# GNN and mixture-of-experts kernel: second expert weights in two slots by block parity

## The edit

The second weights get two slots of their own, chosen by block parity. SyncE loads them next to the first weights, when the expert of block t differs from that of block t-2, after `second(t-2)` is done. The loads in the attention stage and the single wait for all sixteen go; TensorE waits for its slot's load in every block and no longer reads the expert's number.

```diff
-        w2_all = sb("w2_all", [P, E, FC * C])
+        w2_sb = sb("w2_sb", [P, 2, FC * C])
...
-        w2_loaded = sem("w2_loaded")
+        w2_loaded = sems("w2_loaded", 2)
...
-            def attention_and_w2(t):
-                attention(t)
-                if t.c % 2:
-                    e = t.i * (U // 2) + (t.c - B_FULL) // 2
-                    sp.dma_start(w2_all[:, bass.ds(e, 1), :].rearrange("p o (c n) -> p (o c) n", n=C),
-                                 w2[bass.ds(e, 1)].rearrange("o (c p) n -> p (o c) n", p=P)).then_inc(w2_loaded, 16)
...
-            steps(sp, B_FULL, B_FULL + 2 * E - 1, attention_and_w2)
-            for t in range(B_FULL + 2 * E, B_END + 1):
+            steps(sp, B_FULL, B_LAST, attention)
+            for t in range(B_LAST + 1, B_END + 1):
                 attention(Tile(t))
...
                 new = w1_view[bass.ds(e, 1)].rearrange("o p k f -> p (o k) f")
+                new2 = w2[bass.ds(e, 1)].rearrange("o (c p) n -> p (o c) n", p=P)
+                to2 = w2_sb[:, u].rearrange("p (c n) -> p c n", n=C)
                 if has(t - 2, BLOCKS):
                     old = expert(sp, t - 2)
                     wait_apart(sp, (hidden_done, t, -1))
                     sp.dma_start(w1_sb[:, u], new, cond=(e != old)).then_inc(w1_loaded[u], 16)
+                    wait_apart(sp, (expert_done, t, -1))
+                    sp.dma_start(to2, new2, cond=(e != old)).then_inc(w2_loaded[u], 16)
                 else:
                     sp.dma_start(w1_sb[:, u], new).then_inc(w1_loaded[u], 16)
+                    sp.dma_start(to2, new2).then_inc(w2_loaded[u], 16)
...
             def second(t):
                 u = t.c % 2
-                e = expert(pe, t)
                 wait_tiles(pe, hT_ready, t, plus=1)
+                wait_filled(pe, w2_loaded, t)
...
-                                   w2_all[:, bass.ds(e, 1), f * C:(f + 1) * C].rearrange("p o c -> p (o c)"),
+                                   w2_sb[:, u, f * C:(f + 1) * C],
...
-            pe.wait_ge(w2_loaded, 16 * E)
```

## The program it belongs to

```python
N, C, E, K, F = 6250, 256, 16, 2, 512
x = x + gnn(layernorm(x), edges)        # 4 heads of 64, one gathered pair of rows a node
z = layernorm(x)
logits = z @ gate_w + gate_b
topk_vals, topk_idx = top_k(logits, K);  topk_w = softmax(topk_vals)
h = relu(einsum("bsh,ehf->bsef", z, w1) + b1)          # w1: 16 x 256 x 512
expert_out = einsum("bsef,efh->bseh", h, w2) + b2      # w2: 16 x 512 x 256
y = z + sum(topk_w * expert_out[topk_idx])
out = x + layernorm(y) * gamma + beta                  # all in float32
```

## The kernel as it stood

| | |
|---|---|
| median of 3 runs | 796.62 us (790.36 to 802.41) |
| the profiled execution: span | 791.8 us |
| PE busy | 685.8 us (87%) |
| POOL, DVE, ACT busy | 463.6, 384.7, 364.0 us |
| L673, hidden layer, PE MATMUL | x1664, 206.2 us |
| L684, second product, PE MATMUL | x832, 197.3 us |
| HBM read, written | 111.65 MB, 26.48 MB |

### Profiler output for the unedited kernel

The page is one execution under the profiler, slowest core; times in us unless marked ns, Lnnn a source line. Parts: engine busy times, 40 slices in busy tenths (PEclk is TensorE's granted clock), DMA queues, the critical chain, the costliest instruction groups (busy, mean ns, idle before and its releaser), DMA issues.

```text
span 791.8 us, 20554 instructions
## 1 busy us (share of the span) xinstructions
PE 685.8 (87%) x4374; PEld 601.8 (76%) x4375; DVE 384.7 (49%) x1546; ACT 364.0 (46%) x1120; POOL 463.6 (59%) x590
## 2 busy tenths in 40 slices
PE   0889999999609879999999999999999999599880
PEld 0779888889503269899999999899999999476550
DVE  2578888888697612222222222222222222189993
ACT  1668888888204212223223323232233223399981
POOL 6877888884300035666566566566665665157774
PEclk9989999999655569999999999999999999799995
DMA  4275777774100023322332323524523433267771
GB/s 112 87 239 161 226 219 215 208 218 149 49 0 0 9 86 114 123 70 69 120 119 72 123 66 124 165 70 126 163 74 122 139 106 118 79 197 226 218 211 67
DMA packets 61740, 100.12 MB, mean 126 GB/s; under 512 B 9656, under 2 KB 37503, under 8 KB 61568
## 3 DMA queue, kind: packets, MB, share of 16 engines
q1 hardware_dynamic: 47008, 60.29, 24.9%
q0 software_dynamic: 14688, 39.34, 16.5%
HBM read 111.65 MB, written 26.48 MB: 174 GB/s over the span
## 4 chain that ended last, share of the span: by engine, by line
PE 56%; issue 17%; POOL 15%; DVE 7%; DMA 2%; POOLq 1%; DVEq 0%; ACT 0%; SPq 0%
PE bank L673 22%; PE bank L684 21%; POOL x_sd L503 5%; PE bank L650 4%; POOL w_sb L503 4%; PE bank L662 3%; POOL moe_out L565 3%; POOL rs L509 2%; PE bank L582 1%; DVE x_all L1058 1%; PE bank L594 1%; DMA z_in<-z_rows,g_idx 1%; PE bank L614 1%; POOL moe_rows L540 1%; DVE bn_y L1052 1%
## 5 line engine op out<-in xcount | busy, mean ns | idle before, releaser
L781 ACT ACTIVATE hT<-bank,b_cols 128x128 f32<-128x128 f32 x416 | 118.9, 368 | 288.0 <-PE bank L673 288.0
L673 PEld LDWEIGHTS bank<-zT_in,w_sb 128*128 128x128 f32 x1664 | 205.2, 194 | 7.1 <-issue 0.9
L673 PE MATMUL bank<-zT_in,w_sb 128*128 128x128 f32 x1664 | 206.2, 278 | 1.1 <-issue 0.6
L684 PE MATMUL bank<-w_all,hT 128*128 x832 | 197.3, 380 | 1.9 <-issue 1.9
L684 PEld LDWEIGHTS bank<-w_all,hT 128*128 128x128 f32 x832 | 150.0, 190 | 19.7 <-issue 3.5
L533 POOL DMA_INDIRECT z_in<-z_rows,g_idx x104 | 110.0, 1058 | 90.8 <-POOL g_idx L531 89.9
L540 POOL DMA_INDIRECT moe_rows<-moe_out,s_idx x104 | 106.6, 1025 | 77.6 <-issue 59.1
L1026 DVE COPY zT_in<-bank 128x256 f32<-128x256 f32 x104 | 44.2, 425 | 163.1 <-PE bank L662 161.6
L1035 DVE TENSOR_TENSOR moe_out<-bank,b_all 128x256 f32<-128x256 f32 x104 | 44.1, 424 | 145.7 <-PE bank L684 145.7
L711 PE MATMUL bank<-x_sd,w_sb 128*128 128x256 f32 x196 | 55.6, 408 | 11.6 <-DMA x_sd<-moe_rows 11.3
L582 PE MATMUL bank<-parts,ident 128*128 128x64 f32 x392 | 54.8, 284 | 10.7 <-ACT parts L739 9.6
(11 more groups left out here) (132 smaller groups left out, 991.8 us busy)
## 6 DMA issues: line engine op xcount, KB each, us to landing
w_sb<-in_L_ffn_w_dram SPq DMA_DIRECT2D x104, 512.0 KB
x_sd<-moe_rows SPq DMA_DIRECT2D x49, 256.0 KB, 3.1
w_all<-in_L_ffn_w_dram SPq DMA_DIRECT2D x16, 512.0 KB
x_own<-in_x_dram SPq DMA_DIRECT2D x49, 128.0 KB
z_rows<-z_last SPq DMA_DIRECT2D x49, 128.0 KB
out_dram<-moe_out SPq DMA_DIRECT2D x49, 128.0 KB, 2.2
b_all<-in_L_ffn_b_dram SPq DMA_DIRECT2D x1, 2048.0 KB, 9.3
z_in<-z_rows,g_idx POOLq DMA_INDIRECT x104, 2.9
```

The costliest lines, as they stand in the source:

```text
L673: mm = pe.matmul(bank[2 + u][:, f * P:(f + 1) * P], w1_sb[:, t.c % 2, k, f * P:(f + 1) * P], zT_in[:, u, k * P:(k + 1) * P], start=(k == 0 ...
L684: mm = pe.matmul(bank[4 + u][:, 0:C], hT[:, u, f * P:(f + 1) * P], w2_all[:, bass.ds(e, 1), f * C:(f + 1) * C].rearrange("p o c -> p (o c) ...
L781: a = act.activation(hT[:, u, f * P:(f + 1) * P], bank[2 + u][:, f * P:(f + 1) * P], ACT.Relu, bias=b1_cols[:, bass.ds(e * FC + f, 1)])
```

## On the chip

New time over old: 1.076, so slower.

| | before | after |
|---|---|---|
| median of 4 runs | 795.17 us (790.36 to 802.41) | 852.67 us (847.85 to 854.58) |
| ratio to before, 95% interval | | 1.076 (1.0705 to 1.0814) |
| span of the profiled execution | 791.8 us | 852.8 us |
| start of the first hidden layer | 282.33 us | 284.66 us |
| start of the last hidden layer | 673.78 us | 736.11 us |

The starts are those of block 0's and block 103's first matmul of the hidden layer. Of the 61.0 us by which the spans differ, 60.0 arose between them, in the expert stage; 2.3 us came before it, and what follows it was 1.3 us shorter.

A forecast was written before the change was run, and what follows sets the result against it. TensorE was taken to set the pace at 3.73 us a block; 2.3 us at each of fifteen changes (35 us) and 1 us at the start, added to 796.6 us, gave 832 us, range 812 to 856.

The forecast's parts named there:

- TensorE bounds the expert stage, 3.73 us a block, nothing waited: Expert stage: hidden layer 1.78 us, turn 0.22 and second product 1.73 make 3.73 us a block, with nothing between.
- Freeing the attention stage of eight megabytes brings nothing: Attention stage: its chain runs through GpSimd's gathers and issue, not the loads, so removing eight megabytes counts for nothing.
- The loads of second weights don't hold TensorE themselves: Expert stage: the second weights, issued at second(t-2)'s end, are needed later than the first weights and don't hold TensorE.
- One load takes 4.0 us from release to landing: Weight loads of 512 KB: about 2.0 us from release to data and 2.0 us of data, which can't overlap between loads.
- The load of the change's first block is 0.3 us late: First-weight load of block t: held until second(t-3) ends, it has 3.73 us, so about 0.3 us late.
- The load of the second block is 2.0 us late, because the second weights' data goes ahead of it: First weights of t+1, behind t's second weights: land 6.0 us later where 3.73 + 0.3 are there.
- In sum 2.3 us a change: Expert stage: some 2.3 us lost at each of fifteen changes of expert, 35 us in all.
- The start adds 1 us: Start: two more loads beside the first gather may add 1 us.
- A fall of the clock would add: After the stalls: a drop of the granted clock would add to the forecast time; no size given.
- The rival: Expert stage: the added transfers, sharing queue and memory with first weights and gathers, cost the time; no chance given.

## Afterwards

### Why the prediction was right, and which terms were off

The main cause of the slowdown is where the wait for the second product was put: in SyncE's ordered program, ahead of the first-weight load of the next block, so that at each of the fifteen changes of expert TensorE waits for first weights twice, once for each of the two slots. The kernel went from 795.17 to 852.67 us, 7.6%, and 60.0 us arose in the expert stage. With the second-weight load put one step later, behind the first-weight load, and with all bytes kept, the kernel took 798.62 us, 1.0074 times the time before. With the same instructions and the two loads of a step in the other order, the expert stage alone was 37.2 us longer.

- **TensorE bounds the expert stage, 3.73 us a block, nothing waited.** Right: after the change the undisturbed blocks still follow each other at 3.73 us, and all of the loss lies at the changes.
- **Freeing the attention stage of eight megabytes brings nothing.** Right. From 100 to 200 us the share of the DMA engines fell from 0.69 to 0.45 and TensorE issued 727 matmuls where it had issued 726.
- **The loads of second weights don't hold TensorE themselves.** Right: the second product waited 0.0 us.
- **One load takes 4.0 us from release to landing.** Right if it is counted from its issue: in the fifteen first loads of a change the hidden layer began 3.7 to 4.6 us after the issue, mean 4.0. The prediction counted from the end of the hidden layer at 325.88, and SyncE had issued that load at 326.30. The Trainium skill, "DMA: Bandwidth & Descriptors", Rules for kernel authors, says to issue a transfer early and wait on its semaphore late, so that its fixed cost overlaps. The trace agrees: the kernel before had released this load 5.7 us ahead and did not wait for it, the changed one 3.73 us ahead, less SyncE's own time, and waited at all fifteen changes.
- **The load of the change's first block is 0.3 us late.** Mis-sized: 2.39 us on average. This step took the load as issued when the second product ends. SyncE then still had its own instructions to run, two reads of expert numbers and register work, and issued it 2.0 us later in the change shown, 392.55 to 394.55. Two more such reads made the expert stage 16.9 us longer, 1.13 us a change, so this time goes straight into the result.
- **The load of the second block is 2.0 us late, because the second weights' data goes ahead of it.** Right in kind: it took 5.3 us on average from its issue to the hidden layer's start, where a load with nothing issued just ahead took 4.0, and where the same load took 3.7 to 4.3 us in the kernel with the wait alone and no second-weight load. So the data ahead cost 1.3 us and not 2.0. Against that the load was issued 2.0 to 2.8 us after the product's end and not at once, and the first wait, longer than forecast, put off the time at which it was due. That the size came out near, 1.71 us, is luck: these errors offset each other.
- **In sum 2.3 us a change.** It was 4.1 us, 61.5 us in all for 35. The forecast of 832 us missed 852.67 by 21 us and its range of 812 to 856 held it, by 3 us. That is in part luck too: the room above 832 was left for a fall of the clock and for slower data, and what filled most of it was SyncE's own time, of which the sum held no more than the 0.4 us from 325.88 to 326.30.
- **The start adds 1 us.** Near. The wait for the first gathered rows grew from 7.9 to 10.1 us; in the three other kernels that load second weights there it was 8.7 to 9.4, and 7.6 in the one that doesn't.
- **A fall of the clock would add.** It hardly did. In 7 changes of 15 the granted clock went from its higher level (2.4 GHz) to half of it (1.2 GHz) after the first wait. In these the second block lost 1.72 us, in the other eight 1.71: work at half the clock took the time in which TensorE would have waited for the next load, which was issued 5.3 us ahead of the hidden layer in both. An eighth fall, after the second wait of the last change, cost the last block 1.7 us. With the wait alone, where the second load had nothing ahead of it, four falls did cost: the second block lost 1.7 us there and 0.64 or less elsewhere. The Trainium skill, "TensorE: Matmul & The Clock Gate", What's actually happening, has it that the default is the throttled state and that activity releases it. The trace agrees: 1.00 was granted before the wait at one of these changes, 0.50 in 400 to 403 us behind it, and 1.00 again after unbroken work. Not every wait was followed by a fall: after eight of 1.9 to 2.9 us the clock stayed.

The rival, the cost of the thirty 512 KB loads that the expert stage now has to carry besides (15.7 MB; 8.4 MB more over the whole kernel), is ruled out by the run at 798.62 us, which moves them too. The wait alone, put into the kernel before, with all sixteen second weights resident, lengthened the expert stage by 37.7 us. The remaining 22 us go with having the second-weight loads in the stage as well, each with its issue, its share of SyncE's step and its data: 16 us fell on the second block of each change, where that data goes ahead, 2.5 us on the first, and 3.9 us on the stage's first blocks and its last. How much of this is issue and how much data was not measured apart.

### What to carry to other kernels

An issuing engine's program is one ordered list: before a wait is added to it, ask which loads stand behind that wait and when each is due, and put the load that is due last behind the others. Add the issuing engine's own instructions to the path, the reads of numbers above all; here two reads and some register work cost half as much as the transfer itself. When a wait leaves less slack than one load takes, its whole shortfall returns at every change, however small the transfer's share of the bandwidth.

### What the runs showed of the hardware

- SyncE took about 0.56 us for one read of an expert number (1.13 us for two, from the time that two more of them cost), 0.38 us to issue a load and 0.07 us to pass over one whose condition is false.
- HBM reads rose by 157.79 - 111.65 = 46.14 MB, while the queue's bytes rose by 68.68 - 60.29 = 8.39 MB. The difference, 37.75 MB, is 72 times 512 KB, and 72 is the number of second-weight loads skipped by their condition (104 - 32). With the same figure of 157.79 MB the reordered kernel took 798.62 us, so whatever is counted there cost little. Whether these bytes are really read was not tried.
- A wait of 2.0 to 2.6 us on TensorE, between stretches of unbroken work, was followed by a fall of the granted clock in 7 changes of 15, and waits of 1.9 to 2.9 us in the other eight of the same execution were not.
